# A selective-scan and snake-convolution kernel: the state sum of block 0 written by its last multiply, and a shorter small-logarithm in softplus

### What is the reference?

```python
xz = xf @ W_in                       # 8 tokens of 32 channels for each pixel
xs = jnp.concatenate([xp, xp[:, ::-1]], axis=0)      # both directions
delta = jax.nn.softplus(dts + b_dt)
def step(hst, inp):
    d_t, u_t, B_t, C_t = inp
    dA = jnp.exp(d_t[:, :, None] * A)
    hst = dA * hst + (d_t * u_t)[:, :, None] * B_t[:, None, :]
    y_t = jnp.einsum('bdn,bn->bd', hst, C_t)
    return (hst, y_t)
ys = scan(step, 0, ...)  + xs * Ds
y = (y1 + y2[:, ::-1]) * gelu(z, approximate=False)
y = y @ W_out                        # then group norm, gain and shift, x + y
```

### Which lines change?

The last multiply of block 0 (decay times the backward state) is no longer done at the group's end into PSUM with an addition at the start of the next group. One multiply, behind the first multiply of the next group, writes the state block in SBUF, and the addition of the block's own input is left out. What was left out is returned in the sum over states, where the B*C term of block 0 is doubled by the weights of `half32`. TensorE's matmul for block 0's next decay factor waits for that multiply. In the softplus, log(1+e) for small e becomes e times a parabola: one more ScalarE operation (128 x 1024), and VectorE takes four steps in place of six.

```diff
-        DSTEPS = 5
+        DSTEPS, SOFT = 3, 6
-        CPER = 16
+        CPER = 15
@@ spread_delta, TensorE
                 if not lead:
-                    pe.wait_ge(chain, T.at(CPER * GROUPS, CPER * (more - 1) + USED[q]))
+                    pe.wait_ge(outer, T.at(GROUPS, more))
@@ softplus, ScalarE
-                    fn(sp_u[:], sp_u[:], ACT.Square, scale=-0.5, bias=logc[:, 5:6]).then_inc(soft_act, 1)
+                    fn(sp_u[:], sp_u[:], ACT.Square, scale=-RISE, bias=logc[:, 5:6]).then_inc(soft_act, 1)
+                    after(4)
+                    fn(sp_u[:], sp_u[:], ACT.Identity, bias=logc[:, 6:7]).then_inc(soft_act, 1)
@@ delta_step, VectorE
                 if n == 0:
-                    dve.wait_ge(soft_act, T.at(5, 5 * more + 5))
-                    nc.vector.tensor_scalar(sp_e[:], sp_e[:], SMALL, None, ALU.min).then_inc(soft_vec, 1)
+                    dve.wait_ge(soft_act, T.at(SOFT, SOFT * more + SOFT))
+                    stt(out=sp_u[:], in0=sp_e[:], scalar=SMALL, in1=sp_u[:],
+                        op0=ALU.min, op1=ALU.mult).then_inc(soft_vec, 1)
                 if n == 1:
-                    stt(out=sp_u[:], in0=sp_u[:], scalar=7.0 / 18, in1=sp_e[:],
-                        op0=ALU.add, op1=ALU.mult).then_inc(soft_vec, 1)
-                if n == 2:
                     stt(out=delta[:, buf, :, :], in0=delta[:, buf, :, :], scalar=0.0, in1=du[:, buf, :, :],
                         op0=ALU.max, op1=ALU.add).then_inc(soft_vec, 1)
+                if n == 2:
+                    stt(out=delta[:, buf, :, :], in0=delta[:, buf, :, :], scalar=logc[:, 2:3], in1=sp_u[:],
+                        op0=ALU.subtract, op1=ALU.add).then_inc(soft_vec, 1)
                 if n == 3:
-                    stt(out=sp_u[:], in0=sp_u[:], scalar=1.0, in1=sp_e[:],
-                        op0=ALU.subtract, op1=ALU.mult).then_inc(soft_vec, 1)
-                if n == 4:
-                    stt(out=delta[:, buf, :, :], in0=delta[:, buf, :, :], scalar=logc[:, 2:3], in1=sp_u[:],
-                        op0=ALU.subtract, op1=ALU.subtract).then_inc(soft_vec, 1)
-                if n == 5:
                     tt(du[:, buf, :, :], delta[:, buf, :, :], u[:, buf, :, :], ALU.mult).then_inc(delta_ok, 1)
@@ VectorE
-            def outer_block(T, gi, more):
+            def last_step(T, gi, more):
                 at = (gi - 1) % GROUPS
-                dve.wait_ge(chain, T.at(CPER * GROUPS, CPER * more))
-                tt(S[:, at % 2, 0, :], moved[:, (at + 7) % 2, :], g[:, at % 2, 0, :], ALU.add).then_inc(outer, 1)
+                dve.wait_ge(exp_done, T.at(BLKS * GROUPS, BLKS * more))
+                tt(S[:, at % 2, 0, :], dec[:, 0, :], Y[:, 0, :], ALU.mult).then_inc(outer, 1)
@@ tile_steps, VectorE
-                    f = [moved[:, (gi + n) % 2, :] for n in range(CPER)]
+                    f = [moved[:, n % 2, :] for n in range(7)]
...
-                        k.after(-1)
+                        k.after(-3)
                     m = k.step(tt(f[1], a[1], x[0], ALU.mult))
                     if gi or not T.first:
-                        outer_block(T, gi, gi)
+                        k.after(0)
+                        last_step(T, gi, gi)
...
                     assert k.step(tt(s[1], s[1], f[6], ALU.add)) == BOTH[1]
-                    k.after(m)
-                    dve.wait_ge(exp_done, T.at(BLKS * GROUPS, BLKS * gi + BLKS))
-                    assert k.step(tt(f[7], a[0], y0, ALU.mult)) == USED[0]
@@ weights
+    d["half32"][:, 0:32] *= 2
```

More of the change, by code:

```diff
@@ L1 @@
+import math
 import concourse.bass as bass
@@ L81, in two_layer_program @@
         eps = sb("eps", [P, 1])
-        logc = sb("logc", [P, 6])
+        RISE, MID, REST = math.sqrt(0.3275552771), -0.7631784827, 0.8092182177
+        logc = sb("logc", [P, 7])
         arena = sb("arena", [P, ARENA])
@@ L234, in two_layer_program @@
         NORMS = 3
-        CPER = 16
+        CPER = 15
         BOTH = {3: 10, 2: 13, 1: 15, 0: 16}
-        USED = {3: 7, 2: 10, 1: 13, 0: 16}
+        USED = {3: 7, 2: 10, 1: 13}
         BOTH = {3: 9, 2: 12, 1: 15}
@@ L852, in after @@
                 def after(n):
-                    act.wait_ge(soft_act, T.at(5, 5 * more + n))
+                    act.wait_ge(soft_act, T.at(SOFT, SOFT * more + n))
                 if part == 0:
@@ L1268, in tile_steps @@
                     assert m == USED[3]
-                    if soft:
-                        delta_step(T, nb, 1, 4)
                     k.after(m)
@@ L1276, in tile_steps @@
                     assert m == USED[2]
-                    if soft:
-                        delta_step(T, nb, 1, 5)
                     if gi == 0 and not T.first:
@@ L1512, in _ @@
             dve.memset(gns[:], 0.0).then_inc(consts, 1)
-            for n, value in enumerate((-SMALL, 1.0 + SMALL, 0.0, 0.0, SMALL, SMALL / 2 - 1.0 / 3)):
+            for n, value in enumerate((-SMALL, 1.0 + SMALL, 0.0, 0.0, SMALL, RISE * (SMALL + MID), REST)):
                 dve.memset(logc[:, n:n + 1], value)
@@ L1532, in one_image @@
                 T = Tile(image * TILES, TILES, 0)
-                outer_block(T, 0, 0)
+                dve.wait_ge(chain, T.at(CPER * GROUPS, 0))
+                last_step(T, 0, 0)
                 gate(T, 1, 1, 0)
```

### Where does the old version spend its time?

The page is one execution under the profiler, slowest core; times in us unless marked ns, Lnnn a source line. Parts: engine busy times, 40 slices in busy tenths (PEclk is TensorE's granted clock), DMA queues, the critical chain, the costliest instruction groups (busy, mean ns, idle before and its releaser), DMA issues. The chain is left out here.

```text
span 9578.5 us, 79532 instructions
## 1 busy us (share of the span) xinstructions
PE 7040.4 (74%) x14768; PEld 2263.9 (24%) x14768; DVE 7592.3 (79%) x11580; ACT 3213.0 (34%) x4647; POOL 5306.8 (55%) x4102
## 2 busy tenths in 40 slices
PE   6666666799666666679966666667996666666899
PEld 1111111244111111124411111113441111111344
DVE  6999999842799999984279999998427999999841
ACT  3333433212433433321243343332124334333222
POOL 5778778100578778810058787881006887888000
PEclk6666666899666666689966666668996666666899
DMA  4555555100455555510045555551005555555000
GB/s 133 154 153 151 148 157 153 53 8 16 126 155 153 153 151 154 151 49 8 16 130 157 153 151 154 153 153 42 8 16 138 155 153 148 156 154 152 34 8 18
DMA packets 363788, 1071.60 MB, mean 112 GB/s; under 512 B 43056, under 2 KB 61880, under 8 KB 361400
## 3 DMA queue, kind: packets, MB, share of 16 engines
q1 hardware_dynamic: 363448, 1068.36, 40.8%
HBM read 992.69 MB, written 75.50 MB: 112 GB/s over the span
## 5 line engine op out<-in xcount | busy, mean ns | idle before, releaser
L451 POOL TENSOR_TENSOR arena<-arena 128x512 f32<-128x512 f32 x2048 | 2741.9, 1370 | 2224.7 <-DMA arena<-scr 2211.4
L442 POOL TENSOR_TENSOR arena<-arena 128x512 f32<-128x512 f32 x2048 | 2597.1, 1268 | 1359.3 <-DVE arena L1223 463.5
L524 PE MATMUL p_six<-arena,w_spread 32*128 32x512 f32 x1024 | 968.4, 1043 | 1717.3 <-DVE p_six L1302 1714.0
L892 ACT ACTIVATE p_six<-arena,a_neg 128x512 f32<-128x512 f32 x1536 | 1032.2, 689 | 1472.8 <-DVE p_six L1267 688.8
L543 PE MATMUL p_y<-arena,gather 128*32 128x512 f32 x4096 | 894.0, 940 | 176.5 <-POOL arena L442 175.6
L524 PEld LDWEIGHTS p_six<-arena,w_spread 32*128 32x128 f32 x1024 | 230.8, 279 | 2157.6 <-DVE p_six L1302 2142.0
L874 ACT ACTIVATE arena<-p_misc 128x512 f32<-128x512 f32 x512 | 305.6, 597 | 1156.1 <-PE p_misc L518 907.4
L1464 DVE TENSOR_TENSOR arena<-arena,img 128x512 f32<-128x512 f32 x64 | 44.1, 693 | 735.8 <-ACT arena L1052 735.8
L518 PE MATMUL p_misc<-arena,copy_b 32*128 32x512 f32 x512 | 517.9, 1112 | 124.1 <-ACT arena L874 118.8
L518 PE MATMUL p_misc<-arena,copy_c 32*128 32x512 f32 x512 | 527.5, 1131 | 107.0 <-ACT arena L874 106.6
L1241 DVE TENSOR_TENSOR p_six<-p_six,arena 128x512 f32<-128x512 f32 x512 | 355.6, 695 | 279.9 <-ACT p_six L892 155.5
(11 more groups left out here) (164 smaller groups left out, 12539.5 us busy)
## 6 DMA issues: line engine op xcount, KB each, us to landing
arena<-scr SPq DMA_DIRECT2D x1536, 512.0 KB, 4.7
arena<-scr SPq DMA_DIRECT2D x512, 256.0 KB, 4.9
scr<-arena SPq DMA_DIRECT2D x448, 128.0 KB, 3.6
xt<-in_x_pair SPq DMA_DIRECT2D x64, 256.0 KB, 4.8
arena<-in_x SPq DMA_DIRECT2D x4, 4096.0 KB, 12.5
out<-arena SPq DMA_DIRECT2D x32, 512.0 KB, 2.7
wx<-in_block SPq DMA_DIRECT2D x8, 1920.0 KB, 8.6
c_dsc<-in_dsc SPq DMA_DIRECT2D x1, 768.0 KB
```

The costliest lines, as they stand in the source:

```text
L442: nc.gpsimd.tensor_tensor(S[:, gi % 2, q, :], S[:, gi % 2, q, :], crep[:, buf, q, :], ALU.mult).then_inc(w_ready, 1)
L451: nc.gpsimd.tensor_tensor(g[:, gi % 2, q, :], du_s[:, q, :], brep[:, q, :], ALU.mult).then_inc(g_done, 1)
L524: mm(dec[:, q, :], w_spread[QS[q], gi % GPH, :], delta[QS[q], buf, gi // GPH, :], start=True, stop=True).then_inc(delta_mm, 1)
L892: fn(dec[:, q, :], src, ACT.Exp, scale=a_neg[:, gi:gi + 1]).then_inc(exp_done, 1)
```

### What were the times without the change?

| | |
|---|---|
| median of 3 runs | 9583.1 us (9581.6 to 9587.73) |
| the profiled execution | 9580.26 us, span 9578.5 us |
| VectorE busy | 7592.3 us (79% of the span) |
| GpSimd busy | 5306.8 us (55%) |
| TensorE busy, granted clock | 7040.4 us (74%), mean 0.731 of full |
| ScalarE busy | 3213.0 us (34%) |
| VectorE in the slices of the scan | nine tenths or more in nearly all |

### What did the forecast say?

VectorE looked binding, but the chain through TensorE and ScalarE was to lengthen several groups: 5.6 us lost less 4.0 gained, net 1.6 us a tile, times 64 about 100 us more: 9680 us, range 9400 to 9840.

### Faster or slower?

Slower: a run takes 1.6% more time than it did.

The changed kernel takes 9734.9 us (median of 4 runs, 9733.36 to 9747.85) against 9585.42 us before (four runs, one more than in the section above): a ratio of 1.0159, 95% interval 1.0142 to 1.0177. It is slower by about 150 us, though VectorE has less to do.

What follows compares the result with a forecast made beforehand.

Steps and rivals of the forecast that it cites:

- The work taken away: VectorE in the scan: a multiply per group and two operations per tile go, 505 us at most, nearer 450.
- the place of a wait: TensorE's spread matmul waits for the new multiply, 1.3 us later; whatever follows in TensorE's order comes later by about that.
- group 3: B and C matmul later, one more ScalarE operation of about 1.15 us before the exponentials: about 2.3 us more.
- Groups 0 and 5: These groups of a tile, together with group 2, were to gain some 1.2 us.
- Group 1: The group of a tile with the outputs: was to grow by perhaps 0.5 us.
- Group 4: The group of a tile where the softplus steps lie: was to gain 2.8 us.
- Groups 6 and 7: Late repeats of C delay ScalarE's exponentials, VectorE gains nothing: group 7 grows some 1.4 us, group 6 has the same build.
- group 2: This group of a tile was to gain, some 1.2 us together with groups 0 and 5.
- The other side: TensorE at full clock, chains fit under VectorE's shorter one in most groups: about 9330 us; chance of faster 0.28.

### Why was the prediction right?

The kernel became slower, 9734.9 us where 9680 was forecast, inside the range of 9400 to 9840, and for the cause that was forecast. The nearness of the two numbers is in part luck, as the terms below show.

**The work taken away was sized rightly, and did not set the time.** The forecast gave up to 505 us of VectorE's work, nearer 450; 478.7 us went. At the same time VectorE's idle time ahead of the groups' first multiply rose from 279.9 to 901.3 us.

**Main cause: the place of a wait.** The prediction held that the spread matmul (TensorE's matmul for block 0's next decay factor), which now waits for the multiply behind the next group's first one, starts some 1.3 us later, and that TensorE's order carries this to all that follows. In the tiles read, the spread of group 7 started 1.35 us behind the group's first multiply, where before it started with it. With that wait alone moved in the kernel before, and all its work kept, the kernel took 9995 us, 412 us more. With TensorE's wait taken out of the changed kernel (the decay factor kept in SBUF, so that ScalarE waits in its place) it took 9379.7 us, 355 us less than with it and 2.1% less than before. So the cause is shown from both sides: the change takes work off VectorE and lengthens a loop through TensorE and ScalarE which is in several groups the longer of the two.

**The softplus part is a gain.** Alone it brought 98 us (9484.6 us). Its added ScalarE operation of 1.15 us made group 3 (a tile has eight groups) longer by 0.88 us by itself; in the whole change, where TensorE's matmul of B and C comes late as well, group 3 grew from 11.26 to 13.55 us, 2.3 us as forecast.

**Term by term.** The lengths are means over the 56 tiles that are neither first nor last of an image, before against after. Groups 0 and 5 gained 0.60 and 0.59 us. Group 1 lost 0.55 (0.5 forecast), but the cause given for it is not settled: with the wait alone moved it grew by 0.39, and with the wait taken out of the changed kernel it did not come back (12.41 us). Group 4 gained 3.36 us (2.8 forecast), since two of the steps that stayed got shorter as well: the first takes 1214 ns where a like step took 1655, the last 1654 where it took 1858. Groups 6 and 7 lost 1.04 each in the mean (1.4 forecast); group 7's median went from 12.2 to 13.7, but 20 of its 56 tiles before took 13.4 to 13.7 us already.

**The term that was mis-sized is group 2.** The forecast had it gain with groups 0 and 5; it lost 2.49 us, from 11.86 to 14.35. What the forecast left out is TensorE's clock. In one tile before, TensorE stood idle for 1.77 us ahead of group 2's spread and was granted 1.00 of its clock over the stretch that follows; in one after, it stood idle for 3.42 us and was granted 0.75, falling from 2.4 to 1.2 GHz in part of the step sizes' matmuls, so that the second matmul of the step sizes' output took 1.96 us where it had taken 1.12. Over all 56 tiles the granted clock at the start of group 2 (its first 6.1 us) fell from 0.88 to 0.67. With that idle time filled by two matmuls, and the spread just as late, it was 1.00, group 2 came to 11.52 us, a gain on before as the forecast had it, and the kernel to 9626 us. Filling the gap thus gave back 109 of the 150 us (other groups lost 0.9 us a tile by it).

The Trainium skill says, on the page "TensorE: Matmul & The Clock Gate" (Part 1), that the array runs at 1.2 or at 2.4 GHz depending on how busy it has been; the granted clock of 1.00, 0.75 and again 1.00 agrees.

**What was luck.** With the clock held up in group 2 the changed kernel is only about 40 us slower than before, where the forecast had about 100. Groups 4, 6 and 7 came out better than forecast by 1.3 us a tile together, and group 2 worse by 2.5 us or more; two errors of opposite sign brought the total near.

**The other side.** The forecast's way to a faster time was a full clock in all the stretches where the chains run. It did not come: over the 56 tiles the granted clock of groups 6 and 7 was 0.57 and 0.50 after, against 0.53 and 0.50 before.

### What carries over to other kernels?

Before taking an operation off the busiest engine, follow who waits for it and where that wait stands in the other engine's program: if the signal moves later, all that follows in that engine's order moves with it, and the loop through the other engines can become the longer one even where their busy shares are low. Group lengths over a tile show which loop sets each stretch, and a wait can be priced alone by moving it with no work changed. A later start can also leave TensorE idle for longer and at its lower clock behind it, so price a stretch of short dependent matmuls at both levels (here the same pair took 1.12 or 2.07 us), and look whether the stretch still has slack for the slower one.

### What did the runs show of the hardware?

In the changed kernel with block 0's decay factor kept in SBUF, VectorE's last multiply (128 x 512) has both operands in SBUF. It took 1367 ns in the median (1106 in the mean, 679 at the least), against 679 in the changed kernel, where one operand is in PSUM. The timeline shows GpSimd at work as it starts:

```profile
950.37 1.26 POOL L447 TENSOR_TENSOR arena<-arena 128x512 f32<-128x512 f32 x1 [0.66 <-DVE arena L1300]
950.81 1.37 DVE L1227 TENSOR_TENSOR arena<-th,arena 128x512 f32<-128x512 f32 x1
```

GpSimd's operation ends at 951.63, and the multiply 0.55 us later, at 952.18. Of the 512 multiplies 316 took over 1.3 us, and each of these started with 0.77 us or more of a GpSimd operation still to run; the other 196, which started with GpSimd idle or within 0.22 us of the end of its operation, took 0.77 us at most. In the convolutions, where GpSimd has nothing to do, an addition of the same size with both operands in SBUF takes 681 ns. The Trainium skill, "SBUF — State Buffer" (sections "SBUF: two separate sides" and "Who interferes with whom"), says that such an operation contends with GpSimd's reads and that the second to start waits for the first to finish; these rows agree, though the 0.55 us is a little less than the 0.68 us of a multiply beside an idle GpSimd.
